# Subtracting rounded tables from PSUM instead of SBUF in a recommendation tower

### What does this kernel compute?

```python
e = stack([tbl_f[ids[:, f]] for f in range(26)], axis=1)        # 512 x 26 x 128
sd = einsum('bfd,bd->bf', e, dense)                             # 26 products with dense
pairs = einsum('bfd,bgd->bfg', e, e)[:, iu, ju]                 # 325 pairs, f < g
h = concatenate([dense, sd, pairs, dense], axis=1)              # 512 x 607
h = maximum(h @ W_top1 + b_top1, 0)                             # 512
h = maximum(h @ W_top2 + b_top2, 0)                             # 256
y = h @ W_top3                                                  # 1
```

### Which lines change?

TensorE multiplies each rounded table with a rounded identity and leaves the product in PSUM, in pieces of up to 512 columns (two per table, three for the two larger ones). VectorE subtracts this copy, piece by piece, instead of the one in SBUF. There are three table buffers instead of two and two for `table_low` instead of three. The weights' loads wait for the eighth lookup, and the sum of the two dense weight blocks moves behind the first tile's packing. The last lines of TensorE's order for tiles 2 and 3 are the same before and after.

```diff
-TABLE_BUFFERS = 2
-SPLIT_BUFFERS = 3
+TABLE_BUFFERS = 3
+HIGH_BUFFERS = 3
+LOW_BUFFERS = 2
+SHOWN = 512
...
+        high_ps = [h2_ps[:, 0, :], h2_ps[:, 1, :], pairs_ps[:, 0, :]]
...
+        def shown_columns(j):
+            columns = CHUNKS_OF[j] * DIM
+            return [(first, min(first + SHOWN, columns)) for first in range(0, columns, SHOWN)]
...
                 load_table(j)
                 if j + 1 < LOOKUPS:
                     load_lookup_ids(sp, j + 1)
+            sp.wait_ge(looked_up, LOOKUPS - 2)
             sp.dma_start(w_pairs_sb[:, :, :],
...
+            def show_high(j):
+                pe.wait_ge(table_high_split, j + 1)
+                if j > 0:
+                    pe.wait_ge(table_low_split, j)
+                for piece, (first, end) in enumerate(shown_columns(j)):
+                    if piece == 2:
+                        pe.wait_ge(act_bank_copied, 1)
+                    last = nc.tensor.matmul(high_ps[piece][:, 0:end - first], ident_rounded[:, :],
+                                            table_high[j % HIGH_BUFFERS][:, first:end], start=True, stop=True)
+                last.then_inc(high_shown, 1)
...
                     for c in chunks:
                         last = nc.tensor.matmul(lookup_ps[j % 2],
-                                                table_low[j % SPLIT_BUFFERS][:, c * DIM:(c + 1) * DIM],
+                                                table_low[j % LOW_BUFFERS][:, c * DIM:(c + 1) * DIM],
                                                 one_hot[j % 2][c][:, :], start=False, stop=(c == CHUNKS_OF[j] - 1))
+                    if chunks[0] == 0 and j + 1 < LOOKUPS:
+                        show_high(j + 1)
...
+            pe.wait_ge(ident_rounded_set, 1)
+            show_high(0)
...
+            act.wait_ge(ident_set, 1)
+            nc.scalar.copy(ident_rounded[:, :], ident[0:LOOKUP_PARTS, :]).then_inc(ident_rounded_set, 1)
...
             def split_table_low(j):
                 dve.wait_ge(table_high_split, j + 1)
-                columns = CHUNKS_OF[j] * DIM
-                nc.vector.tensor_tensor(table_low[j % SPLIT_BUFFERS][:, 0:columns],
-                                        table[j % TABLE_BUFFERS][:, 0:columns],
-                                        table_high[j % SPLIT_BUFFERS][:, 0:columns], ALU.subtract).then_inc(table_low_split, 1)
+                dve.wait_ge(high_shown, j + 1)
+                for piece, (first, end) in enumerate(shown_columns(j)):
+                    last = nc.vector.tensor_tensor(table_low[j % LOW_BUFFERS][:, first:end],
+                                                   table[j % TABLE_BUFFERS][:, first:end],
+                                                   high_ps[piece][0:LOOKUP_PARTS, 0:end - first], ALU.subtract)
+                last.then_inc(table_low_split, 1)
...
-            dve.wait_ge(lookup_copied, LOOKUPS)
-            dve.wait_ge(weights_loaded, WEIGHT_LOADS)
-            nc.vector.tensor_tensor(w_dense2_sb[:, 0, :], w_dense2_sb[:, 0, :], w_dense2_sb[:, 1, :],
-                                    ALU.add).then_inc(w_dense_summed, 1)
...
                 copy_transposed_bank(t + 1, 2)
-                if t > 0:
+                if t == 0:
+                    dve.wait_ge(weights_loaded, WEIGHT_LOADS)
+                    nc.vector.tensor_tensor(w_dense2_sb[:, 0, :], w_dense2_sb[:, 0, :], w_dense2_sb[:, 1, :],
+                                            ALU.add).then_inc(w_dense_summed, 1)
+                else:
                     rectify_second(t - 1)
```

More of the change, by code:

```diff
@@ L99, in dlrm_tower @@
         table = [sb(f"table{i}", [LOOKUP_PARTS, LOOKUP_CHUNKS * DIM]) for i in range(TABLE_BUFFERS)]
[L100 to L103, removed]
+        table_high = [sb(f"table_high{i}", [LOOKUP_PARTS, LOOKUP_CHUNKS * DIM], fp32r) for i in range(HIGH_BUFFERS)]
+        table_low = [sb(f"table_low{i}", [LOOKUP_PARTS, LOOKUP_CHUNKS * DIM], fp32r) for i in range(LOW_BUFFERS)]
         one_hot = [[sb(f"one_hot{i}_{c}", [LOOKUP_PARTS, BATCH], fp32r) for c in range(LOOKUP_CHUNKS)]
@@ L122, in dlrm_tower @@
         ident = sb("ident", [128, 128])
+        ident_rounded = sb("ident_rounded", [LOOKUP_PARTS, 128], fp32r)
         h2_ps = pb("h2_ps", [128, 2, 512])
@@ L150, in dlrm_tower @@
         table_low_split = sem("table_low_split")
+        ident_rounded_set = sem("ident_rounded_set")
+        high_shown = sem("high_shown")
         dve_one_hot_set = sem("dve_one_hot_set")
@@ L296, in look_up @@
                             pe.wait_ge(act_one_hot_set, ACT_CHUNKS_BEFORE[j] + c - DVE_CHUNKS[j] + 1)
-                        nc.tensor.matmul(lookup_ps[j % 2], table_high[j % SPLIT_BUFFERS][:, c * DIM:(c + 1) * DIM],
+                        nc.tensor.matmul(lookup_ps[j % 2], table_high[j % HIGH_BUFFERS][:, c * DIM:(c + 1) * DIM],
                                          one_hot[j % 2][c][:, :], start=(c == 0), stop=False)
@@ L461, in split_table_high @@
                 act.wait_ge(table_loaded[j % TABLE_BUFFERS], (j // TABLE_BUFFERS + 1) * 32)
-                if j >= SPLIT_BUFFERS:
-                    act.wait_ge(looked_up, j - SPLIT_BUFFERS + 1)
+                if j >= HIGH_BUFFERS:
+                    act.wait_ge(looked_up, j - HIGH_BUFFERS + 1)
                 columns = CHUNKS_OF[j] * DIM
-                nc.scalar.copy(table_high[j % SPLIT_BUFFERS][:, 0:columns], table[j % TABLE_BUFFERS][:, 0:columns]
+                nc.scalar.copy(table_high[j % HIGH_BUFFERS][:, 0:columns], table[j % TABLE_BUFFERS][:, 0:columns]
                                ).then_inc(table_high_split, 1)
```

### Where does the old version spend its time?

One profiled execution on the slowest core, in us unless ns is written; L12 is line 12 of the kernel. 1 busy time (PEld: TensorE's weight loads), 2 busy tenths in 40 slices (PEclk: granted clock), 3 DMA queues, 4 the chain that ended last, 5 costly groups with the idle time before them and its releaser, 6 DMA issues.

```text
span 124.6 us, 3463 instructions
## 1 busy us (share of the span) xinstructions
PE 101.2 (81%) x1506; PEld 85.3 (68%) x1506; DVE 63.1 (51%) x123; ACT 55.0 (44%) x89; POOL 79.1 (63%) x72
## 2 busy tenths in 40 slices
PE   5939999999999999844859993209999979649992
PEld 3527888888888777633749992109898969549890
DVE  2279899989999999200560035400203453113212
ACT  4363799997984994100650108003201632304120
POOL 2188798898899998787787878877777781000000
PEclk9995999999999999996555699955999999995999
DMA  2999988778859895122111212112212120000000
GB/s 54 254 273 279 235 239 220 238 210 235 245 170 264 273 318 197 47 57 57 55 50 47 68 47 61 33 54 55 55 50 61 50 59 22 5 5 0 6 0 0
DMA packets 7027, 14.49 MB, mean 116 GB/s; under 512 B 1825, under 2 KB 2851, under 8 KB 7012
## 3 DMA queue, kind: packets, MB, share of 16 engines
q1 hardware_dynamic: 4820, 9.81, 27.4%
q0 software_dynamic: 2048, 4.20, 12.2%
q10 hardware_dynamic: 144, 0.26, 0.9%
HBM read 14.26 MB, written 0.00 MB: 114 GB/s over the span
## 4 chain that ended last, share of the span: by engine, by line
POOL 50%; PE 25%; issue 14%; DMA 6%; ACT 3%; DVE 1%
POOL rows L277 50%; PE h_ps L327 7%; PE h_full_ps L361 7%; PE gram_ps L375 4%; DMA ids_sb<-in_ids_gathered 4%; PE h_full_ps L350 3%; ACT feats L203 2%; DMA rows<-in_tbl,ids_sb 2%; PE h_ps L337 2%; PE gram_ps L315 2%; PE pairs_ps L387 1%; DVE h_t L599 1%; PE pairs_ps L315 0%; ACT pairs L522 0%; ACT gram_by_sample L518 0%
## 5 line engine op out<-in xcount | busy, mean ns | idle before, releaser
L277 POOL DMA_INDIRECT rows<-in_tbl,ids_sb x64 | 78.3, 1223 | 23.2 <-issue 19.2
L577 DVE TENSOR_SCALAR one_hot<-lookup_ids,row_number 125x512 fp32r<-125x512 int32 x69 | 28.7, 483 | 4.5 <-DMA lookup_ids<-in_ids_looked_up 3.6
L297 PE MATMUL h_full_ps<-one_hot,table_high 125*128 125x512 f32 x84 | 24.2, 415 | 0.0
L301 PE MATMUL h_full_ps<-one_hot,table_low 125*128 125x512 f32 x84 | 23.0, 399 | 0.0
L375 PE MATMUL gram_ps<-feats 128*32 128x27 f32 x1024 | 13.6, 200 | 7.3 <-issue 5.5
L301 PEld LDWEIGHTS h_full_ps<-one_hot,table_low 125*128 125x128 f32 x84 | 16.3, 195 | 3.8
L297 PEld LDWEIGHTS h_full_ps<-one_hot,table_high 125*128 125x128 f32 x84 | 15.8, 195 | 3.8 <-ACT resident L474 0.7
L375 PEld LDWEIGHTS gram_ps<-feats 128*32 128x32 f32 x1024 | 11.7, 115 | 9.8 <-issue 7.4
L610 DVE STREAM_TRANSPOSE gram_by_sample<-gram_ps 128x416 f32<-128x416 f32 (+1 forms) x8 | 4.6, 612 | 24.2 <-PE gram_ps L375 24.2
L203 ACT COPY feats<-pairs_ps 128x512 f32<-128x512 f32 x8 | 8.5, 1058 | 14.9 <-PE pairs_ps L315 14.9
L466 ACT CAST table_high<-table 125x1024 fp32r<-125x1024 f32 (+1 forms) x10 | 10.9, 1092 | 6.9 <-DMA table<-in_tbl 6.9
(11 more groups left out here) (39 smaller groups left out, 72.2 us busy)
## 6 DMA issues: line engine op xcount, KB each, us to landing
table<-in_tbl SPq DMA_DIRECT2D x8, 448.0 KB
lookup_ids<-in_ids_looked_up SPq DMA_DIRECT2D x9, 256.0 KB, 4.7
table<-in_tbl SPq DMA_DIRECT2D x2, 560.0 KB
rows<-in_tbl,ids_sb POOLq DMA_INDIRECT x64, 3.0
w_pairs_sb<-in_w_pairs SPq DMA_DIRECT2D x1, 702.0 KB
w_sb<-in_W_top SPq DMA_DIRECT2D x1, 512.0 KB
w_dense_sb<-in_w_dense SPq DMA_DIRECT2D x1, 512.0 KB
table<-in_tbl SPq DMA_DIRECT2D x8, 52.0 KB
```

The source lines that it names most:

```text
L277: nc.gpsimd.indirect_dma_start(out=rows[t][:, slot, :], out_offset=None, in_=gathered_tables[slot], in_offset=bass.IndirectOffsetOnAxis(ap ...
L297: nc.tensor.matmul(lookup_ps[j % 2], table_high[j % SPLIT_BUFFERS][:, c * DIM:(c + 1) * DIM], one_hot[j % 2][c][:, :], start=(c == 0), sto ...
L301: last = nc.tensor.matmul(lookup_ps[j % 2], table_low[j % SPLIT_BUFFERS][:, c * DIM:(c + 1) * DIM], one_hot[j % 2][c][:, :], start=False, ...
L577: nc.vector.tensor_scalar(one_hot[j % 2][c][:, :], lookup_ids[0:LOOKUP_PARTS, j, :], row_number_column(row_number, j, c), None, ALU.is_equ ...
```

### How fast was the old version?

| what | value |
|---|---|
| median of three runs | 128.12 us (126.3 to 129.44) |
| profiled execution: time, span of the trace | 126.38 us, 124.6 us |
| TensorE busy | 101.2 us (81%), 1506 instructions |
| VectorE, ScalarE busy | 63.1 us (51%), 55.0 us (44%) |
| GpSimd busy, of it the 64 gathers | 79.1 us (63%), 78.3 us |
| GpSimd's share of the chain that ended last | 50% |
| subtractions for `table_low` | 12.7 us in 10 instructions |

### Did it help?

New time over old: 0.936, so faster.

The changed kernel takes 117.78 us (median of four runs, 117.49 to 119.03) against 127.21 us of the kernel before in the same series. The ratio is 0.936, with a 95% interval of 0.924 to 0.948: faster by 6.4%. The ratio compares fast runs alone, on average 118.02 us (all four) with 126.09 us (125.87 and 126.30; the other two of the kernel before, 128.12 and 129.44 us, count as slow). The profiled execution took 117.49 us, its span is 115.7 us.

A forecast was written before the change was run, and what follows sets the result against it. GpSimd's 64 gathers, then TensorE's last two tiles, set the end. Gathers gain 5 us, but payback is capped at 4.6 us (9.4 of waits less 4.8 of products) plus about one for clock: 124.0 us, from 120.5 to 127.8.

The forecast's parts named there:

- the gathers' gain: GpSimd's gathers during the lookups: freed from subtractions reading both operands from SBUF, they were to gain 5 us.
- the one-hot compares hold gathers too, and those stay: VectorE's compares in the lookups: inferred to hold gathers, since the 4.00 us gather is longer than any subtraction.
- the 16 us lost during the lookups: GpSimd up to 50.13 us: 23 gathers took 44.5 us where 28.5 would be needed, so 16 us were lost.
- The cap on what earlier gathers can pay back: TensorE after the lookups: earlier gathers can pay back at most 4.6 us, plus about one for the clock.
- TensorE's 9.4 us of waiting for gathers: TensorE's later slack: waits of 2.85 and 5.15 us for tile 2 and 1.4 us for tile 1.
- 4.8 us of added products: TensorE in the lookups: two identity products per table, three for the last two, about 4.8 us in all.
- about one for its clock: TensorE behind the long wait: about one us more gained where the half clock goes.
- The feared stalls of VectorE behind the products: VectorE waiting behind the identity products: with only 1 us won on gathers, the time would stay at 128 us.

### Why was the prediction wrong?

The direction and the mechanism were right; the gain was 8.9 us between the profiled spans where about 4 us had been forecast (124.0 us, from 120.5 to 127.8), and the time of 117.78 us lay below the range.

**Main cause.** VectorE's subtraction with both operands in SBUF holds GpSimd's gathers off; with one operand in PSUM it does not, and the gathers were what set the end. With this operand alone put back into SBUF, and all the rest of the change kept, the kernel took 126.55 us instead of 117.78 us, the mean gather 1196 ns instead of 1064 ns, and TensorE waited 4.42 us for tile 2 again. With all the rest and neither products nor operand it took 128.0 us, against 127.92 us before. With the products and the operand alone it took 120.12 us.

The gathers that began inside a subtraction show it one by one. Undisturbed, a gather takes 0.94 us. In the kernel before, nine began inside a subtraction, and together they took 9.8 us more than nine undisturbed ones. With the operand back in SBUF ten did, and lost 7.1 us. In the changed kernel eleven did, and lost 0.2 us. One of these eleven, from the timelines of GpSimd and VectorE:

```profile
41.65 0.94 POOL L286 DMA_INDIRECT rows<-in_tbl,ids_sb  x1 [0.30 <-issue]
```

```profile
41.15 1.27 DVE L610 TENSOR_TENSOR table_low<-table,h_ps 125x512 fp32r<-125x512 f32 x2
```

The Trainium skill, "SBUF — State Buffer", section "Who interferes with whom", says that a VectorE instruction with two inputs in SBUF contends with a GpSimd instruction that reads SBUF, and that one with at most one such input, outside the two-port modes, does not; the traces agree for these gathers, 1196 against 1064 ns.

**The step that failed first: the gathers' gain was put at 5 us, since "the one-hot compares hold gathers too, and those stay".** The prediction counted as lost to subtractions hardly more than what gathers waited while one ran, about 4.5 us. It noted that some lost more behind one, but put most of the rest of the 16 us lost during the lookups down to the compares. The compares do hold gathers, but what a gather lost to them after a subtraction had held it went as well. Of the 9.8 us that the nine gathers lost, 4.5 us fell into the subtractions and 5.3 us into what VectorE ran behind them. The longest, of 4.00 us, began at 38.19 us inside a subtraction and ended at 42.19 us, 0.12 us after the whole run of compares behind it:

```profile
37.69 1.21 DVE L584 TENSOR_TENSOR table_low<-table,table_high 125x1024 fp32r<-125x1024 f32 x1
38.83 3.24 DVE L577 TENSOR_SCALAR one_hot<-lookup_ids,row_number 125x512 fp32r<-125x512 int32 x8
```

So the gathers' busy time fell by 10.2 us instead of 5, the 48th began 11.3 us earlier, and 36 instead of 24 were out when the lookups ended. The compares are the same 69 instructions of 483 ns before and after, and a gather that met them in the changed kernel took at most 1.28 us.

Which gathers lose against a whole run of compares is settled only in part. The compares alone can hold a gather through their run: with the products and the operand in PSUM alone this took 2.08 us once, and with a 0.22 us subtraction from SBUF added 2.96 us once and 1.68 us twice. During the lookups of the kernel before nine gathers took over 1.4 us, and six of them had begun inside a subtraction; in the changed kernel one did, and it met a copy. That shifted start times of the gathers decide which of them lose against a run fits these traces (the starts are in the last section), but no run varied the start times alone.

**The cap on what earlier gathers can pay back was also too low.** The prediction set it at 4.6 us, TensorE's 9.4 us of waiting for gathers less 4.8 us of added products, plus about one for its clock. The added products cost what was said: the lookups end 4.6 us later. The 9.4 us of waiting went, too. The cap left out two things. First, tile 0's Gram stage became 2.2 us shorter: two pauses of 1.86 and 1.55 us that the profile puts down to no wait became one of 1.28 us. This goes with the added products and not with the gathers, for with the operand back in SBUF there was also one pause, of 1.05 us, and with the buffers and moved loads but without the products the two were 1.82 and 1.41 us. Second, TensorE stood at 1.2 GHz in less of its work: the granted clock, as a share of 2.4 GHz, averaged 0.54 from 56 to 71 us, 0.52 from 81 to 88 us and 0.66 from 110 to 115 us before, and 0.57 from 67 to 71 us after. The second layer of tile 0 alone went from 3.11 to 1.95 us, which is more than the one us allowed. These two alone would have been worth little: the run with the operand back in SBUF had one pause there and a mean clock of 0.96, and still took 126.55 us, as the gathers set its end.

**What held.** The moved weights and the extra table buffer had no part in the forecast gain, and by themselves they gave nothing that is clear of the spread: 128.0 us in the median, though two of the four runs (123.35 and 125.16 us) lay below all of the kernel before. The feared stalls of VectorE behind the products came to 5.1 us of waiting in the whole kernel; the lookups ended at 56.0 us, as TensorE's added work alone would have it.

### What carries over to other kernels?

When GpSimd's gathers set the end, look at what VectorE reads while they are issued: one operand moved to PSUM was worth 7 to 9 us here (126.55 us in the median, 124.65 us at the least with it back in SBUF, against 117.78 us and 117.49 us), although the products for it cost TensorE 4.6 us. Count as the loss all that the gathers which begin inside the suspected instruction take above their undisturbed time (9.8 us here), and not only the overlap with it (4.5 us), since a gather that it has held can lose against the instructions behind it, too. And when a wait on TensorE's path goes, price the stretch behind it at the full clock: the second layer behind the longest wait went from 3.11 to 1.95 us.

### What did the runs show of the hardware?

A gather that was held through a run of compares ends almost at a fixed distance after the run's last one: 0.12 us after six compares (operand back in SBUF), 0.12 us after nine (buffers and moved loads alone), 0.13 us after nine (products and operand in PSUM alone) and 0.13 us after eight (small subtraction added). The Trainium skill, "SBUF — State Buffer", section "A bandwidth-pool intuition that's wrong (but worth ruling out)", gives about 115 ns after VectorE's end for a DMA held by a copy, and these runs agree. Behind other instructions the distance differed: in the kernel before, the gather of 24.90 us ended 0.82 us after the subtraction that it began in, and the gather of 1.78 us in the changed kernel ended 0.69 us after the copy that it met.

That a gather can lose against a whole run of compares, where another one slips in between two, the prediction had not expected. It goes with where in a compare the gather begins. In the six traces 38 gathers (the first of each kernel left out) began inside a compare with at least five compares still to end. The 24 that began 0.13 us or more after that compare's start were all let go behind the third compare and took 1.01 to 1.25 us. The five that began 0.10 to 0.12 us after it all waited for the end of the run, 2.07 to 2.47 us in all. Of the nine that began within 0.07 us, eight were let go behind the second compare, and one waited for all seven. In the changed kernel every gather that began at 0.10 to 0.12 us had at most four compares left. No run varied this on purpose, and the one gather shows that it is not the whole rule.

TensorE pauses for 0.8 to 2.4 us within the 256 Gram products of tiles 0 and 3, with nothing that the profile shows to wait for. The places go with its program and not with the time: in the four kernels with the 22 added products the pauses come behind the 227th product of tile 0 and the 149th of tile 3, in the two without behind the 126th and the 254th, which are 128 apart, and the 176th. No run isolated why.
